# Gathered rows as the moving operand in units of 16 tokens, a four-part histogram and another attention order

### What does this kernel compute?

```python
# layer 1, feed-forward: product keys; 16 table rows for each token and head
k = einsum('bnhk,bnhkd->bnhd', kv_scores, keys_table[ind])      # 8 heads x 16 rows = 128 rows a token
v = einsum('bnhk,bnhkd->bnhd', kv_scores, values_table[ind])
sim = where(causal, einsum('bihd,bjhd->bhij', q, k), neg)
out = einsum('bhij,bjhd->bhid', softmax(sim), v) ...  @ Wo
# layer 2, feed-forward: gates from a graph attention over edges given by edge_index (2, 262144);
# only edges between existing tokens count; each destination has a count of its edges
# layer 3: attention with a sigmoid gate on its output, then attention with rotary embedding
out = einsum('bhij,bhid->bhjd', attn, v) * gate
```

### Which lines change?

- Weighing: the gathered rows become the moving operand; the token's 128x8 weights are the stationary one, in one of four groups of 32 columns of the array. A unit has 16 tokens, the ring 4 units. A unit takes two calls: 16 matmuls, then (after ScalarE's copy of the sums to `held`) 4 transposes, after which ScalarE saves keys and values. The number of calls in each phase is changed to match.
- Histogram: the matmuls go into four column groups in turn, with the low digits as weights, and one matmul folds the four parts. The comparisons that make the one-hots have the chunk as innermost dimension in both operands (the digits' table is spread to `digit_of` once).
- `attention_rows`: `make(m + 3)` stands before `turn(m)`. With a gate, the projection of image m - 1 follows the sum of image m, has a bank of its own, and VectorE shifts image m + 1 before it gates image m - 1.

```diff
-BT = 5
-GB = GT // BT
-RING = 8
+UNIT = 16
+UNITS = T // UNIT
+RING = 4
...
-            for k in range(BT):
-                mm = self.nc.tensor.matmul(self.sums[:, (j * BT + k) * 8:(j * BT + k + 1) * 8], self.got[:, n % RING * BT + k, :],
-                                           self.spread[:, (n * BT + k) % (SLOTS * TP), :], start=True, stop=True)
+        n, second = divmod(self.given, 2)
+        if n >= self.units:
+            return
+        self.given += 1
+        if second:
+            pe.wait_ge(self.kept, n + 1)
+            for w in range(UNIT // 4):
+                mm = self.nc.tensor.transpose(self.sums[:, w, :], self.held[:, w, :], self.ident)
+            mm.then_inc(self.turned, 1)
+        else:
+            pe.wait_ge(self.spread_ready, (n * UNIT + UNIT - 1) // TP + 1)
+            if n:
+                pe.wait_ge(self.saved, n)
+            pe.wait_ge(self.gathered[n % RING], (n // RING + 1) * 16 * UNIT)
+            for k in range(UNIT):
+                at = k % 4 * 32
+                mm = self.nc.tensor.matmul(self.sums[at:at + 8, k // 4, :], self.spread[:, (n * UNIT + k) % (SLOTS * TP), :],
+                                           self.got[:, n % RING * UNIT + k, :], start=True, stop=True, tile_position=(0, at))
             mm.then_inc(self.weighed, 1)
...
+        if second:
+            act.wait_ge(self.turned, n + 1)
+            self.nc.scalar.copy(self.kv[:, :, n * UNIT:(n + 1) * UNIT], self.sums[:, :, :].rearrange("p w (c e) -> p e (w c)", e=32)[:, 0:8, :]).then_inc(self.saved, 1)
+        else:
+            act.wait_ge(self.weighed, n + 1)
+            self.nc.scalar.copy(self.held[:, :, :], self.sums[:, :, :]).then_inc(self.kept, 1)
...
-                for count in (3, 2, 3):
-                    of.weigh(pe, count)
+                for _ in range(5):
+                    of.weigh(pe)
...
             def project(m):
                 pe.wait_ge(s["out_saved"], m + 1)
+                if gate is not None and m >= 1:
+                    pe.wait_ge(s["added"], m)
                 for j in range(nb):
-                    mm = M(psO[0:D, PROJ:PROJ + N], wo[:, j, :], ot[:, m % 2, j, :], start=(j == 0), stop=(j == nb - 1))
+                    mm = M(psP, wo[:, j, :], ot[:, m % 2, j, :], start=(j == 0), stop=(j == nb - 1))
...
+                if m + 3 < I:
+                    make(m + 3)
                 if not over_queries:
                     turn(m)
-                if m + 3 < I:
-                    make(m + 3)
                 sum_v(m)
-                if keys_of:
-                    keys_of.weigh(pe, beats[m])
-                project(m)
+                if keys_of and beats[m]:
+                    keys_of.weigh(pe)
+                if gate is None:
+                    project(m)
+                elif m >= 1:
+                    project(m - 1)
...
             for m in range(I):
+                if m + 1 < I:
+                    shift(m + 1)
                 if m >= 1:
                     gated(m - 1)
-                if m + 1 < I:
-                    shift(m + 1)
                 norm(m)
...
-                if m >= 1:
+                if gate is None and m >= 1:
                     add(m - 1)
+                if gate is not None and m >= 2:
+                    add(m - 2)
...
                 for i in range(LC):
-                    mm = M(psH, hot_hi[:, k % 2, i, :], hot_lo[:, k % 2, i, :], start=False, stop=False, skip_group_check=True)
+                    at = i % 4 * LOW
+                    mm = M(psP[at:at + LOW, :], hot_lo[:, k % 2, :, i], hot_hi[:, k % 2, :, i], start=False, stop=False, skip_group_check=True, tile_position=(0, at))
                 mm.then_inc(s["hot_used"], 1)
-                if k % 3 < 2:
-                    keys_of.weigh(pe, 1)
+                if k % 4 == 3:
+                    keys_of.weigh(pe)
...
-                    last = V.tensor_tensor(to[:, k % 2, :, :], digits[:, d, k * LC:(k + 1) * LC].unsqueeze(2).to_broadcast([128, LC, n]),
-                                           digit[:, 0:n].unsqueeze(1).to_broadcast([128, LC, n]), ALU.is_equal)
+                    last = V.tensor_tensor(to[:, k % 2, :, :], digits[:, d, k * LC:(k + 1) * LC].unsqueeze(1).to_broadcast([128, n, LC]),
+                                           digit_of[:, 0:n, :], ALU.is_equal)
```

More of the change, by code:

```diff
@@ L290, with __init__ @@
 class Gathers:
-    def __init__(self, nc, sb, ps, table, kv):
-        self.nc, self.table, self.kv = nc, table, kv
-        self.got = sb("got", [128, RING * BT, 2 * D])
+    def __init__(self, nc, sb, ps, table, kv, zero, ident):
+        self.nc, self.table, self.kv, self.zero, self.ident = nc, table, kv, zero, ident[:, :]
+        self.got = sb("got", [128, RING * UNIT, 2 * D])
         self.idxT = sb("idxT", [128, T], U32)
         self.spread = sb("spread", [128, SLOTS * TP, 8])
-        self.sums = ps("sums", [128, 512])
+        self.held = sb("held", [128, UNIT // 4, 2 * D])
+        self.sums = ps("sums", [128, UNIT // 4, 128])
@@ L303, in __init__, with signals @@
[L303 to L308, removed]
+        self.given = self.done = 0
+        self.units = 0
+    def signals(self):
+        return [self.weighed, self.kept, self.turned, self.saved, self.index_ready, self.spread_ready] + self.gathered
     def slot(self, t):
-        return t % SLOTS * TP, -(-(t - SLOTS + 1) * TP // BT) if t >= SLOTS else 0
+        return t % SLOTS * TP, -(-(t - SLOTS + 1) * TP // UNIT) if t >= SLOTS else 0
@@ L314, in scored @@
     def scored(self, tiles):
-        self.batches = TILES[tiles - 1][1] // BT
+        self.units = TILES[tiles - 1][1] // UNIT
     def issue(self, pool):
-        for n in range(B // GROUP * GB):
-            if n == 0 or self.tiles_of(n) > self.tiles_of(n - 1):
-                pool.wait_ge(self.index_ready, self.tiles_of(n))
+        for n in range(UNITS):
             if n >= RING:
                 pool.wait_ge(self.weighed, n - RING + 1)
-            for k in range(BT):
-                t = n * BT + k
-                pool.indirect_dma_start(out=self.got[:, n % RING * BT + k, :], out_offset=None, in_=self.table,
-                                        in_offset=bass.IndirectOffsetOnAxis(ap=self.idxT[:, t:t + 1], axis=0)).then_inc(self.gathered[n % RING], 16)
@@ L329, in weigh @@
[L329 to L338, removed]
-                mm = self.nc.tensor.matmul(self.sums[:, (j * BT + k) * 8:(j * BT + k + 1) * 8], self.got[:, n % RING * BT + k, :],
-                                           self.spread[:, (n * BT + k) % (SLOTS * TP), :], start=True, stop=True)
-            mm.then_inc(self.weighed, 1)
-            self.n_weighed += 1
-        if count:
-            self.beats.append(count)
@@ L346, in keep_kv @@
[L346 to L353, removed]
+            for k in range(UNIT):
+                t = n * UNIT + k
+                if t % TP == 0:
+                    pool.wait_ge(self.index_ready, t // TP + 1)
+                pool.indirect_dma_start(out=self.got[:, n % RING * UNIT + k, :], out_offset=None, in_=self.table,
+                                        in_offset=bass.IndirectOffsetOnAxis(ap=self.idxT[:, t:t + 1], axis=0)).then_inc(self.gathered[n % RING], 16)
@@ new lines, in clear, with weigh @@
+    def clear(self, pe):
+        for w in range(UNIT // 4):
+            self.nc.tensor.matmul(self.sums[:, w, :], self.zero, self.zero, start=True, stop=True)
+    def weigh(self, pe):
+        n, second = divmod(self.given, 2)
[4 more added lines that the diff above has]
+            pe.wait_ge(self.kept, n + 1)
+            for w in range(UNIT // 4):
+                mm = self.nc.tensor.transpose(self.sums[:, w, :], self.held[:, w, :], self.ident)
[5 more added lines that the diff above has]
+            pe.wait_ge(self.gathered[n % RING], (n // RING + 1) * 16 * UNIT)
+            for k in range(UNIT):
+                at = k % 4 * 32
+                mm = self.nc.tensor.matmul(self.sums[at:at + 8, k // 4, :], self.spread[:, (n * UNIT + k) % (SLOTS * TP), :],
+                                           self.got[:, n % RING * UNIT + k, :], start=True, stop=True, tile_position=(0, at))
+            mm.then_inc(self.weighed, 1)
@@ new lines, in keep @@
+    def keep(self, act):
+        n, second = divmod(self.done, 2)
+        if self.done >= self.given:
+            return
+        self.done += 1
+        if second:
[4 more added lines that the diff above has]
+            self.nc.scalar.copy(self.held[:, :, :], self.sums[:, :, :]).then_inc(self.kept, 1)
@@ L355, in left @@
     def left(self, groups):
-        return groups * GB - self.n_saved
+        return 2 * -(-groups * GT // UNIT) - self.given
 def catch_up(nc, tag, keys, groups):
@@ L366, in _ @@
             for _ in range(count):
-                keys.weigh(pe, 1)
+                keys.weigh(pe)
         @on(nc.scalar)
@@ L371, in _ @@
             for _ in range(count):
-                keys.keep_kv(act)
+                keys.keep(act)
```

(74 more changed lines are left out.)

28 lines of the change are left out of this document (15 added, 13 removed).

### Where does the old version spend its time?

How to read it: one execution, slowest core, us unless ns; L and a number is a source line. 1 busy time by engine, 2 the same in 40 slices (tenths; PEclk the granted TensorE clock), 3 DMA queues, 4 the chain that set the end, 5 groups by cost and what they waited for, 6 DMA issues and landing times. The chain is left out here.

```text
span 2624.6 us, 36053 instructions
## 1 busy us (share of the span) xinstructions
PE 1698.4 (65%) x13382; PEld 1317.6 (50%) x13382; DVE 1421.8 (54%) x3637; ACT 676.8 (26%) x1411; POOL 1141.5 (43%) x1157
## 2 busy tenths in 40 slices
PE   2766516775774577864685657746597786674588
PEld 1653314564563456653565656645596433353444
DVE  3763484257138314469349764406654795475544
ACT  2442322222132113322130001304000394343322
POOL 3210027777777777777778887760100000000000
PEclk9887556655665565555555555555797598755589
DMA  5300001211221122111211111110000001000000
GB/s 187 129 1 9 1 13 51 53 52 49 53 53 51 51 53 53 51 51 51 83 51 38 42 42 47 52 49 1 1 1 1 0 1 40 1 1 1 1 0 5
DMA packets 42307, 96.57 MB, mean 37 GB/s; under 512 B 20206, under 2 KB 22958, under 8 KB 40729
## 3 DMA queue, kind: packets, MB, share of 16 engines
q0 software_dynamic: 33280, 68.22, 9.9%
q1 hardware_dynamic: 5432, 23.82, 2.5%
q10 hardware_dynamic: 3425, 2.27, 0.3%
HBM read 93.97 MB, written 0.27 MB: 36 GB/s over the span
## 5 line engine op out<-in xcount | busy, mean ns | idle before, releaser
L326 POOL DMA_INDIRECT beside_got<-in_f_table,beside_idxT x1040 | 1074.2, 1033 | 470.9 <-issue 312.0
L339 PE MATMUL beside_sums<-beside_spread,beside_got 128*128 128x8 f32 x2080 | 430.6, 342 | 253.6 <-DMA beside_got<-in_f_table,beside_idxT 227.7
L339 PEld LDWEIGHTS beside_sums<-beside_spread,beside_got 128*128 128x128 f32 x2080 | 421.5, 307 | 272.4 <-issue 265.2
L351 ACT COPY beside_f_kv<-beside_sums 128x40 f32<-128x40 f32 (+2 forms) x143 | 30.1, 211 | 644.9 <-PE beside_sums L339 644.9
L1467 PE MATMUL f_edges_c<-f_edges_hot 128*104 128x260 bf16 x960 | 112.2, 281 | 31.0 <-DVE f_edges_hot L1517 30.7
L1467 PEld LDWEIGHTS f_edges_c<-f_edges_hot 128*104 128x104 bf16 x960 | 110.6, 131 | 32.6 <-DVE f_edges_hot L1517 31.5
L1185 DVE TENSOR_TENSOR f_hist_hot_hi<-f_hist_digits,beside_digit 128x1518 bf16<-128x1518 bf16 x45 | 78.0, 1734 | 52.3 <-PE f_hist_h L1144 52.3
L124 POOL MEMSET f_ln_eps<- 128x1 f32 x3 | 0.3, 98 | 212.2 <-POOLq L2376 102.2
L1673 PE MATMUL f_gat_banks<-f_gat_z,f_gat_hp 104*32 104x260 f32 x320 | 78.3, 401 | 19.0 <-DVE f_gat_z L1763 19.0
L190 POOL MEMSET f_top_tri<- 65x16 f32 (+1 forms) x2 | 0.3, 128 | 195.2 <-POOLq L2214 185.4
L1144 PE MATMUL f_hist_h<-f_hist_hot_lo,f_hist_hot_hi 128*33 128x32 bf16 x2070 | 68.7, 189 | 25.2 <-DVE f_hist_hot_lo L1185 25.2
(11 more groups left out here) (507 smaller groups left out, 3675.8 us busy)
## 6 DMA issues: line engine op xcount, KB each, us to landing
beside_got<-in_f_table,beside_idxT POOLq DMA_INDIRECT x1040, 2.5
images<-in_x SPq DMA_DIRECT2D x8, 2048.0 KB, 9.2
w_f_w<-in_f_w SPq DMA_DIRECT2D x1, 1536.0 KB
beside_src<-in_f_src SPq DMA_DIRECT2D x1, 1024.0 KB
beside_dst<-in_f_dst SPq DMA_DIRECT2D x1, 1024.0 KB
w_tok_wv<-in_tok_wv SPq DMA_DIRECT2D x1, 512.0 KB
w_a_wkv<-in_a_wkv ACTq DMA_DIRECT2D x1, 512.0 KB
w_f_keys<-in_f_keys ACTq DMA_DIRECT2D x1, 512.0 KB, 3.3
```

The lines of the kernel that those rows point to most:

```text
L326: pool.indirect_dma_start(out=self.got[:, n % RING * BT + k, :], out_offset=None, in_=self.table, in_offset=bass.IndirectOffsetOnAxis(ap=s ...
L339: mm = self.nc.tensor.matmul(self.sums[:, (j * BT + k) * 8:(j * BT + k + 1) * 8], self.got[:, n % RING * BT + k, :], self.spread[:, (n * B ...
L351: self.nc.scalar.copy(self.kv[:, :, n * BT:(n + count) * BT], self.sums[:, 0:count * BT * 8].rearrange("p (n h) -> p h n", h=8)).then_inc( ...
```

### How fast was the old version?

| | |
|---|---|
| median of 3 runs | 2631.82 us (2629.89 to 2632.39) |
| the profiled execution's own time | 2626.37 us |
| its span | 2624.6 us |
| PE busy | 1698.4 us (65%), 13382 instructions |
| VectorE (DVE) busy | 1421.8 us (54%) |
| ScalarE (ACT) busy | 676.8 us (26%) |
| GpSimd (POOL) busy | 1141.5 us (43%) |
| granted TensorE clock, mean | 0.637 of full speed |

### What did the forecast say?

The prediction took GpSimd's stream of 1040 gathers to bound the kernel from about 405 to 1767 us, with the attention order acting alone behind it. It summed -22 + 4 - 12 - 22 = -52 us to 2580 us, range 2548 to 2612.

### Did it help?

The edit saved 2.2% of the run time.

The changed kernel takes 2572.83 us (median of 4 runs, 2571.76 to 2576.58) against 2632.11 us (2629.89 to 2635.96): a ratio of 0.9776, with a 95% interval of 0.9759 to 0.9793. It is 59.3 us faster.

A forecast was written before the change was run, and what follows sets the result against it.

The forecast's parts named there:

- What bounds the kernel: From about 405 to 1767 us GpSimd's stream of 1040 gathers, one per token, was to bound the kernel.
- The histogram's comparisons, -22 us: Beside the gathers: VectorE's 156 us of comparisons become about 80, the slowed stretch about halves, -22 us on the stream.
- The weighing, no effect on the stream: During the gathers: cheaper weighing on TensorE, spread otherwise over the phases, should not move the end of the stream.
- The tail, +4 us: At the stream's end: a last unit of 16 tokens, a copy, transposes and a second copy add 4 us.
- The gated attention, -12 us: Behind the stream: shifting first hides most of VectorE's 19.1 us wait for the weighted values, -12 us.
- The rotary attention, -22 us: Behind the stream: making projections earlier hides most of VectorE's 32.0 us wait for them behind the transposes, -22 us.

### Why was the prediction right in its sum and wrong in some of its terms?

**What bounds the kernel: right.** The prediction said that GpSimd's stream of 1040 gathers sets the time up to its end, and that what follows adds to it. The stream got 28.9 us shorter in the traces (1389.8 to 1360.9 us), and the two attentions behind it 16.1 and 12.9 us. Together these are 57.9 us, close to the 59.3 us between the medians (2632.11 to 2572.83 us). The main cause is thus double. The attention order gives half: with the old order alone put back the kernel took 2602.48 us, 29.6 us more. The other half is the stream, most of it in the histogram, where the time that gathers spend beyond their undisturbed 0.944 us fell from 44.5 to 19.4 us. The spans of the two traces differ by only 49.8 us, since the one before comes from an execution 5.7 us faster than the median and the one after from one 3.8 us slower: in it the gathers began 3.7 us later, and TensorE was at 1.2 GHz through the last product-key attention, 4.9 us longer. The later start is no cost of the change that the runs show, for it varies between 372.5 and 378.9 us over all kernels. The clock in the last attention stays open (see below). The prediction let the stream begin at about 405 us; it began at 375.2 us, which changes no term.

**The histogram's comparisons, -22 us: near in size (18.5 us), without the way a gather is held up.** The prediction expected them to reach about twice their rate, and they did: 1518 elements in 0.945 us, 1.6 per ns, where it had put 1.8 from another operation. The Trainium skill, "VectorE: DVE Perf Modes", section "What auto-detection actually checks", has it that the engine takes a doubled mode if every tensor is 16-bit with a step of one; the trace agrees, 1.73 us with a repeated innermost element and 0.945 us without. With only the old layout put back, the stream was 18.5 us longer; with the comparisons left out it was 16.7 us shorter than in the changed kernel. The prediction's picture was that the slowed stretch gets shorter, and that held: the gain came from 84 instead of 154 us of comparisons and not from a milder disturbance. What it took for a rate is a lock: a gather that meets a running comparison waits until that one is over and ends 0.90 us later. One gather passed for each slow comparison (a mean step of 1.63 us), one for two fast ones (1.69 us).

**The weighing, no effect on the stream: wrong by about 7 us.** The prediction said that cheaper weighing on TensorE and its other spread would not move the stream's end, because GpSimd hardly waits for it (4.6 us). With the weighing alone changed, the kernel was 7.3 us faster (ratio 0.9972, interval 0.9957 to 0.9986) and the stream 7.7 us shorter. GpSimd did not wait for TensorE, true, but VectorE did, in 17 pauses of 52.3 us in the histogram, where weighing that is lighter and called half as often left 5 pauses of 26.1 us. The step that failed is to look only at GpSimd's own wait. Each time the comparisons start again, a gather can fall just behind the start of one and wait for nearly all of it, 2.39 us for a gather instead of 0.944 us; 18 gathers took over 1.45 us before and 6 with the weighing alone changed. In the histogram this and the ordinary disturbance come to 5.4 of the 7.7 us. The stream's 28.9 us are then 7.7 us for the weighing (changed alone), 18.5 us for the comparisons' layout (put back alone), and 2.7 us between the two for the four-part matmuls and the attention order.

**The tail, +4 us: too large.** From the last gather to the first use of its sum it is 8.3 instead of 6.8 us, so 1.5 us more: 16 tokens pass in 1.9 us where 5 took 2.27 us, and that pays for most of the turning.

**The gated attention, -12 us: 16.1 us.** The new order was expected to hide most of VectorE's wait for the weighted values, 19.1 us in 16 images. The wait fell to 0.26 us an image, and the step from image to image fell from 4.8 to 3.6 us. TensorE is now busy for 11.64 of 12 us there and sets the step.

**The rotary attention, -22 us: 12.9 us.** This term was the largest miss. The prediction took VectorE's wait of 32.0 us for the projections and let two thirds of it vanish. It fell to 19.4 us only: projections stand ahead of the transposes now, but still behind the image's own output projection and the next scores on TensorE, which wait for ScalarE's copies. The step fell from 5.3 to 4.3 us. The excess of 9 us here was more than made up for by 7 us more on the stream, 4 us more in the gated attention and 2.5 us less in the tail; with some 3 us outside these terms the sum of 2580 us came out 7 us high. That it came out so near is in part luck: three terms missed by 2.5 to 7 us towards a slower kernel, and the fourth by 9 us towards a faster one.

What stays open: with the old comparisons alone put back the time rose by 8.0 us though the stream grew by 18.5 us, since the last product-key attention ran at a higher clock there (mean 0.74 against 0.50, 29.0 against 35.0 us) and the first gather was 4.6 us earlier. That attention took 34.6 to 35.0 us at 0.50 of the clock in four of the six kernels with the new weighing, with the old attention order as with the new one; in the other two it took 31.4 us (0.61) and 29.0 us (0.74), and in the kernel before 30.1 us (0.67). So the order is not what slowed it. The new weighing may be: TensorE sits idle for 16.3 us ahead of the last unit's matmuls, where it was 3.95 us ahead of the last batch's. No run tells this from chance. For the same reason single undone parts don't add up to 59.3 us: the attention order's 29.6, the comparisons' 8.0 and the weighing's 7.3 us leave 14.4 us. The four-part matmuls were not tried by themselves. Of two kernels that both have the old comparisons, the one with four-part matmuls and new attention had a stream 2.7 us shorter, so little of the rest is theirs on the stream.

### What carries over to other kernels?

Where one engine issues a long stream, don't look only at what it waits for: watch the duration of its own instruction by stage, and see whether it locks to another engine's steps. Beside such a stream, make another engine's work both shorter and out of short instructions: cutting each comparison in two, with the work unchanged, gave another 11.9 us (11.5 us of them on the stream). Count how often that work stops and starts again, too. And a wait that a new order should remove is worth only its distance to the next wait in the chain; follow the chain one step further before booking two thirds of it.

### What did the runs show of the hardware?

A gather issued by GpSimd takes 0.944 us, a step of 1.25 us, beside idle VectorE. Beside back-to-back VectorE comparisons with both operands in SBUF its step is a whole number of theirs, the first that is at least 1.25 us: 1 x 1.63, 2 x 0.85, 3 x 0.46 us. The gather is held up almost at its start, and ends 0.90 us after the boundary between two comparisons (all 90 gathers over 1 us in the histogram before, all 44 after). Beside TensorE's matmuls alone the step stays at 1.25 us. The Trainium skill, "SBUF — State Buffer", section "Who interferes with whom", says that a VectorE instruction with two SBUF inputs contends with a GpSimd instruction that reads SBUF, and calls the ports that the two share an exclusive lock. The traces agree: a gather that starts 0.17 us behind a comparison waits for the rest of it and takes 2.39 us. The same section tells of a probe in which tensor_tensor did not stall a DMA, with a reason that it marks as inferred; here tensor_tensor did hold up the gathers, by 7.2 to 44.5 us in the histogram, and the measurement decides. Which read or write of the gather it was, no run here shows.

TensorE's clock can hide a result of some us: the same attention phase took 29 to 35 us in these traces, 35.0 us with a mean grant of 0.50, 30.1 us with 0.67 and 29.0 us with 0.74.
